# Graph network with two layers: eight groups of ids in one start load, five gather buffers for twenty groups, thirteen homes for the table's chunks, the branch before the raw rows

## The chip, the cores and the metric

The kernel runs on one core of a Trainium2 chip. The metric is the device time of one execution in microseconds, the median of several runs. Five engines work side by side and meet at semaphores: TensorE (PE; PEld is its weight load), VectorE (DVE), ScalarE (ACT), GpSimd (POOL) and SyncE (SP). SP, ACT and POOL issue DMAs; sixteen DMA engines carry them.

## The reference

Two layers of message passing over a graph of N = 6250 nodes and E = 106250 edges that are sorted by target node (`dst`):

```python
xs = s @ W_up0 / sqrt(32); xv = einsum('nmc,mk->nkc', v, W_up1) / sqrt(32)   # node table, 128 wide
emb = radial_embedding(edge_weight)                 # 8 numbers per edge
w   = silu(silu(emb @ mlp_w0 + b0) @ mlp_w1 + b1) @ mlp_w2 + b2              # 128 per edge
# four messages per edge from w, xs[src], xv[src] and the unit vector of edge_attr_3
msg = segment_sum(messages, dst); x = layernorm(x + (msg @ W_out) / 16)
# layer 2
h   = relu(x[src] @ mW1a + x[dst] @ mW1b + edge_attr_2 @ mW1c + mb1) @ mW2 + mb2
agg = segment_mean(h, dst); upd = relu([x, agg] @ uW1 + ub1) @ uW2 + ub2 + x
x   = layernorm(x + layernorm(upd) * gamma + beta)
```

## The kernel before

The edges are cut into NG = 104 groups of 1024, each of TPG = 8 tiles of 128 edges. In layer 1 every group goes through these steps:

- GpSimd gathers the table rows of the group's sources, `x_table[src]`, by eight indirect DMAs of 128 rows each (line 774). The row numbers come from a tile of ids, 8 KB per group, loaded by SP (line 580).
- SP loads the embedding `emb_in` in three DMAs (line 586). PE and ACT run the edge's small network (`first_layer` L1274, `second_layer` L1284 and L1289, `third_layer` L1297; ACT L981 and L975). DVE forms the messages `mid` (L1948 to L1962).
- PE sums messages by target with a one-hot matrix (L1329), and DVE adds the window into the accumulator `acc` (L1921).

PE's step n does the second layer of group n-1, the first layer of n, the third layer of n-1, and the sums of n-2. In even steps up to 22 it also spreads the lengths of a further piece of the embedding (`spread`, L1208), which ACT turns into exponentials and DVE splits in three parts (`split`, L1820 to L1827); SP stores them.

Each engine runs its own instruction list in order. The order around the change is this.

*Table.* Before layer 1 PE projects x in NC = 13 chunks of 512 nodes (`project`, L1220), ACT scales each chunk into an SBUF home (`stage_x`, L906) and stores it to `x_table` (L909). There are STAGES = 8 homes, in `mid`; from chunk 8 on ACT waits until earlier stores have landed. SP loads x in eight pieces (`load_x`, L502), then the weights (L523), the first eighth of `evec` (`rhat`), `dst_col`, `w_out`, and the split weights.

*Raw rows.* The table is ready late, so the first RAW = 2 groups are gathered from x itself, and PE, DVE and ACT project the gathered rows afterwards: `turn_raw` (L1241), `turn_copy` (L1852), `project_raw` (L1250) and ACT L919. GpSimd starts group RAW when `rel_ready` is set and all thirteen stores have landed (L761 and L762).

*Buffers.* Groups below RING_GROUPS = 12 use RING = 4 gather buffers: `gx0`, `gx1` and two parts of `x1T`. GpSimd's gather of group n waits there for the messages of group n-4; from group 14 on it waits for those of group n-2, with the two buffers `gx0` and `gx1`. Fourteen groups stand in straight-line code on GpSimd, the rest but two in a loop of two groups.

*Ids.* ACT loads the ids of groups 0 and 1 first of all. SP loads those of group n >= 2 at its step n, once the gather of group n-2 has landed, into one of two tiles.

*Branch.* A flag `gen_i` says whether some group needs a general path. DVE computes it from the targets (`gen_ready`), and every engine reads it and takes one of two branches: the loop of layer 1 stands in both. Before the change the branch comes after the raw rows' work. The branch not taken here is the general one.

*Clearing `acc`.* ACT clears one half (L884), DVE the other in two memsets, before `ranges_spread` (L1830) and between two `turn_copy` (L1856).

After layer 1 the last nodes are normalized, the tables of layer 2 are stored, and GpSimd gathers from `src_table` (L856) for 104 groups again.

## Time and profile before

| | us |
|---|---|
| median of three runs | 2184.56 (2180.17 to 2188.64) |
| the profiled execution | 2179.73 |
| its span (first to last instruction) | 2178.0 |
| GpSimd busy | 1587.2 (73%) |
| PE busy | 1609.6 (74%) |
| VectorE busy | 1319.5 (61%) |
| ScalarE busy | 537.1 (25%) |
| first gather of group 2 | 48.39 |
| last gather of layer 1 | 1080.72 |
| first gather of layer 2 | 1102.35 |

The page gives each engine's busy share over the whole span, and the chain of waits goes back from the last instruction to what released it at each step. "issue" is time in which an engine waited for nothing that the profile shows. A busy share below 100% does not say that an engine is free: GpSimd's 73% leave out the time between two indirect DMAs.

### The profile page before, as it was taken

Reading aid. Unit: us, or ns where it says so; the run is one execution under the profiler, and the core shown is the slowest. Engines: PE = TensorE matmul, PEld = TensorE weight load, DVE = VectorE, ACT = ScalarE, POOL = GpSimd, SP = SyncE. Lnnn points to the kernel's source line nnn. Section 1 sums busy time; section 2 is a strip of 40 time slices with the busy share of each in tenths; the row PEclk is TensorE's granted clock in tenths of the full one; section 3 lists DMA queues with packets and bytes.
Section 4 is the critical chain, followed back from the end, with each engine's and each line's share of the span. In section 5 each row is a group of like instructions: output and inputs, shape, how many; then the busy total and the mean of one; then the engine's idle time right before and its main releaser. Section 6 shows DMA issues by size and latency. Waiting matters only on the chain.

```text
span 2178.0 us, 33595 instructions
## 1 busy us (share of the span) xinstructions
PE 1609.6 (74%) x10597; PEld 1359.8 (62%) x10699; DVE 1319.5 (61%) x2134; ACT 537.1 (25%) x676; POOL 1587.2 (73%) x1675
## 2 busy tenths in 40 slices
PE   5998878878788778888856656776666676776676
PEld 4776666766677667767745656665555555665565
DVE  5988776666676676666734335455455455455567
ACT  4333322222222222222222212222221221222222
POOL 4777777777777777777667777777777777777774
PEclk8999999999999999999978787787887887887787
DMA  7333322222222222323222222222222222222221
GB/s 223 96 98 89 85 72 81 79 64 82 78 67 81 78 67 78 81 77 80 79 60 62 60 60 63 59 65 66 59 66 64 60 65 64 60 65 66 65 63 51
DMA packets 156137, 162.23 MB, mean 74 GB/s; under 512 B 62227, under 2 KB 127463, under 8 KB 155935
## 3 DMA queue, kind: packets, MB, share of 16 engines
q0 software_dynamic: 53184, 109.03, 19.0%
q1 hardware_dynamic: 71711, 36.95, 6.0%
q10 hardware_dynamic: 31168, 15.30, 2.4%
q8 instruction: 42, 0.69, 0.1%
q14 instruction: 32, 0.26, 0.0%
HBM read 142.35 MB, written 18.76 MB: 74 GB/s over the span
## 4 chain that ended last, share of the span: by engine, by line
POOL 52%; issue 26%; PE 7%; DVE 6%; DMA 6%; ACT 1%; DVEq 1%; POOLq 1%; ACTq 0%; SPq 0%
POOL gx L856 33%; POOL gx L774 18%; DMA gx<-x_table,ids 4%; PE ps L1329 2%; PE ps L1297 2%; DVE mid L1957 2%; POOL x1T L774 1%; DVEq L1917 1%; PE ps L1289 1%; DVE mid L1962 1%; DVE mid L1959 1%; DVE dot L1954 1%; ACT hid L975 0%; DVE mid L1950 0%; DMA x_table<-mid 0%
## 5 line engine op out<-in xcount | busy, mean ns | idle before, releaser
L856 POOL DMA_INDIRECT gx<-src_table,ids x831 | 790.6, 951 | 270.2 <-issue 264.4
L774 POOL DMA_INDIRECT gx<-x_table,ids x767 | 727.6, 949 | 245.6 <-issue 228.6
L1329 PE MATMUL ps<-onehot,mid 128*128 128x128 f32 x3324 | 395.9, 278 | 2.1 <-DVE acc L1921 1.2
L1329 PEld LDWEIGHTS ps<-onehot,mid 128*128 128x128 f32 x3324 | 388.1, 195 | 8.6 <-issue 5.8
L1297 PE MATMUL ps<-w,hid 128*128 128x128 f32 x1664 | 245.1, 310 | 178.6 <-DMA emb_in<-emb_d 111.9
L2246 DVE TENSOR_TENSOR mid<-ps,gx 128x1024 f32<-128x1024 f32 x103 | 126.1, 1224 | 357.3 <-DMA gx<-src_table,ids 355.7
L1555 PEld LDWEIGHTS ps<-bwin,onehot_t 128*128 128x128 f32 x1648 | 296.0, 278 | 57.1 <-issue 57.1
L1542 PE MATMUL ps<-rel_in,ones_bf 1*128 1x512 bf16 x208 | 76.5, 453 | 332.9 <-DMA rel_in<-rel_d 275.8
L1555 PE MATMUL ps<-bwin,onehot_t 128*128 128x128 f32 x1648 | 322.0, 375 | 0.0
L1297 PEld LDWEIGHTS ps<-w,hid 128*128 128x128 f32 x1664 | 238.4, 224 | 46.9 <-ACT hid L975 43.9
L1895 DVE TENSOR_TENSOR onehot<-ps,rel 128x1024 f32<-128x1024 f32 x208 | 252.9, 1216 | 0.1
L1948 DVE TENSOR_TENSOR prod<-gx,ps 128x768 f32<-128x768 f32 (+1 forms) x99 | 93.5, 944 | 259.3 <-DMA gx<-x_table,ids 259.1
L1586 PEld LDWEIGHTS ps<-onehot,hrelu 128*128 128x128 f32 x1632 | 232.2, 226 | 6.6 <-issue 5.3
L1586 PE MATMUL ps<-onehot,hrelu 128*128 128x128 f32 x1632 | 234.2, 305 | 0.0
L1542 PEld LDWEIGHTS ps<-rel_in,ones_bf 1*128 1x128 bf16 x208 | 12.0, 96 | 350.8 <-issue 250.5
L1110 ACT CAST onehot_b<-onehot 128x1024 bf16<-128x1024 f32 x103 | 107.6, 1045 | 420.1 <-DVE onehot L1895 407.9
L1112 ACT ACTIVATE hrelu<-mid 128x1024 f32<-128x1024 f32 x103 | 108.9, 1057 | 374.1 <-DVE mid L2246 369.5
L975 ACT ACTIVATE hid<-ps,b 128x512 f32<-128x512 f32 x104 | 71.5, 687 | 484.8 <-PE ps L1289 484.8
L2234 DVE TENSOR_SCALAR onehot_t<-ps,iota_p 125x1024 f32<-125x1024 f32 x104 | 132.0, 1270 | 96.2 <-PE ps L1542 96.1
L1274 PEld LDWEIGHTS ps<-emb_in,w_all 128*128 128x128 bf16 x104 | 10.2, 98 | 204.5 <-DMA emb_in<-emb_d 151.5
L1921 DVE TENSOR_TENSOR acc<-acc,ps 128x256 f32 x205 | 85.2, 415 | 69.4 <-issue 28.3
L1289 PE MATMUL ps<-hid,w 128*128 128x512 f32 x208 | 118.0, 649 | 1.0 <-ACT hid L981 1.0
(243 smaller groups left out, 1586.1 us busy)
## 6 DMA issues: line engine op xcount, KB each, us to landing
gx<-src_table,ids POOLq DMA_INDIRECT x831, 2.5
gx<-x_table,ids POOLq DMA_INDIRECT x767, 2.5
emb_in<-emb_d SPq DMA_DIRECT2D x208, 48.0 KB
bwin<-dst_table SPq DMA_DIRECT2D x104, 62.5 KB
emb_d<-onehot_t SPq DMA_DIRECT2D x39, 128.0 KB
x_table<-mid ACTq DMA_DIRECT2D x13, 256.0 KB
emb_in<-emb_d SPq DMA_DIRECT2D x104, 32.0 KB
ids<-in_ids SPq DMA_DIRECT2D x206, 8.0 KB, 1.6
```

Source lines behind the costliest of these rows:

```text
L774: pool.indirect_dma_start(out=rows[:, t, :], out_offset=None, in_=table, in_offset=bass.IndirectOffsetOnAxis(ap=ids[s][:, t:t + 1], axis=0 ...
L856: pool.indirect_dma_start(out=gx[s][:, t, :], out_offset=None, in_=src_table, in_offset=bass.IndirectOffsetOnAxis(ap=ids[s][:, t:t + 1], a ...
L1110: act.copy(onehot_b[s][:], onehot[s][:])
L1112: act.activation(hrelu[s][:], sums[s], ACT.Relu).then_inc(relu_done, 1)
L1289: pe.matmul(ps[:, 1, :], w1[:], hid[s][:, 0, :], start=True, stop=True).then_inc(h2_mm, 1)
L1297: mm = pe.matmul(ps[:, 2 + 2 * s + h, t * F:t * F + F], hid[s][:, 1, t * P:t * P + P], w2[:, h, :], start=False, stop=(t == 3))
L1329: mm = pe.matmul(outs[c], mid[s][:, t, c * F:c * F + F], onehot[s][:, t, :], start=(t == 0), stop=(t == stop - 1))
L1555: mm = pe.matmul(ps[:, 2 * o + t // 4, col:col + F], onehot_t[o][:, t * P:t * P + P], bwin[o][:], start=True, stop=True)
L1586: mm = pe.matmul(ps[:, 4, c * W:c * W + W], hrelu[s][:, t, :] if c == 0 else ones_bf[:], onehot[s][:, t, :] if c == 0 else onehot_b[s][:, ...
L1895: return dve.tensor_tensor(onehot[s][:], along(ps[:, bank, 0:W], 1, TPG), along(rel[:, bass.ds(n * TPG, TPG)], 2, W), ALU.is_equal)
L2234: dve.tensor_scalar(onehot_t[s][0:WR, :], ps[0:WR, 6:8, :].rearrange("p b e -> p (b e)"), iota_p[0:WR, 0:1], None, ALU.is_equal).then_inc( ...
L2246: add = dve.tensor_tensor(sums[o], pre, gx[o][:], ALU.add)
```

## The change

- Ids: eight slots. ACT loads those of groups 0 to 3 first of all and those of groups 4 to 7 after its two `w_up` pieces. SP loads group n+4 at step n for groups 8 to 21, each into slot `group % 8`; from group 22 on, group n at step n into slots 0 and 1 as before.
- Gather buffers: RING = 5 for groups below 20; the fifth is a third part of `x1T`. The semaphore of the fifth is `gathered_h`, whose counts for the last group are raised by FINAL.
- Table chunks: thirteen homes (`mid`, `onehot[0]`, `onehot_b`, `prod`) and no wait for stores in `stage_x`.
- SP's order: eight of the small weight loads before the last two pieces of x; the large piece of `evec` at step 2 instead of step 1.
- The branch on `gen_i` comes before the raw rows' work, which is now a function `begin()` at the head of both branches, on ACT, PE and DVE.
- The memsets of `acc` stand early on DVE, before its wait for the lengths; DVE's wait for the stores of the table is ahead of `prepare` in step 0.

The diff, without the hunks that only rename `ids[s][:]` or add FINAL:

```diff
 RANGE_BANK = 6
-RING, RING_GROUPS, RAW = 4, 12, 2
+RING, RING_GROUPS, RAW = 5, 20, 2
+IDS, IDS_AHEAD, IDS_GROUPS = 8, 4, RING_GROUPS + 2
 RAW_TURNS, RAW_OUTS = (0, 1, 3, 5), (2, 4, 6, 7)
-RING_LATE = RING_GROUPS // RING * GROUP // TPG
+RING_LATE = (RING_GROUPS // 2 - RING_GROUPS // RING) * GROUP // TPG
 X_LOADS = ((0, 1), (1, 1), (2, 2), (4, 2), (6, 2), (8, 1), (9, 2), (11, 2))
-STAGES = 8
...
         mid_flat = [flat(mid[s]) for s in range(2)]
+        ids = [ids_all[:, k, :] for k in range(IDS)]
+        ids_start = a["ids"][0:IDS * P, :].rearrange("(g p) c -> p g c", p=P)
         xt_stage = [quad(mid_flat[s // 4][:, (s % 4) * 512:(s % 4) * 512 + 512])
-                    for s in range(STAGES)]
+                    for s in range(8)] + [
+            quad(flat(onehot[0])[:, 0:512]), quad(flat(onehot[0])[:, 512:1024]),
+            quad(flat(onehot_b[0]).bitcast(F32)), quad(flat(onehot_b[1]).bitcast(F32)),
+            quad(prod[:].rearrange("p t c k -> p (t c k)")[:, 0:512])]
+        assert len(xt_stage) == NC
...
             x1T[:, k * GROUP:(k + 1) * GROUP].rearrange("p (t f) -> p t f", f=F)
-            for k in range(2)]
+            for k in range(RING - 2)]
             return ring[n % RING] if isinstance(n, int) and n < RING_GROUPS else gx[s]
+        def ids_of(n, s):
+            return ids[n % IDS] if isinstance(n, int) and n < IDS_GROUPS else ids[s]
...
                 k = n % RING
-                return (gathered_ring[k - 2] if k >= 2 else gathered[k]), 128 * (n // RING) + 128
+                sems = (*gathered, *gathered_ring, gathered_h)
+                return sems[k], 128 * (n // RING) + 128
             return gathered[s], 128 * r + (128 - RING_LATE)
+        FINAL = RING_GROUPS // RING * 128
...
             sp.dma_start(w0[NB:2 * NB, HID:P], a["mlp_w0"]).then_inc(w0_in, 16)
-            for k in range(3, len(X_LOADS)):
+            for k in range(3, 6):
-            sp.wait_ge(cleared, 6)
-            load(w_raw[0:32, 0:32], a["w_up0"])
-            for c in range(3):
-                load(w_raw[32 + c:P:3, 32 + 32 * c:64 + 32 * c], a["w_up1"])
-            for h in range(2):
+            def load_half(h):
                 load(b1[rows, :], a["mlp_b1"].unsqueeze(1))
+            sp.wait_ge(cleared, 6)
+            load(w_raw[0:32, 0:32], a["w_up0"])
+            for c in range(3):
+                load(w_raw[32 + c:P:3, 32 + 32 * c:64 + 32 * c], a["w_up1"])
+            load_half(0)
+            for k in range(6, len(X_LOADS)):
+                load_x(k)
+            load_half(1)
...
                     sp.wait_ge(emb_stored[k % 2], 48 * last(max(n // 2, 1), 2, k % 2))
+                early = isinstance(n, int) and n < IDS_GROUPS
+                if early and IDS <= n + IDS_AHEAD < IDS_GROUPS:
+                    m = n + IDS_AHEAD
+                    sp.wait_ge(*landed(m - IDS, s, r))
+                    sp.wait_ge(ids_loaded[s], 16 * (m // 2) + 16 - 8 * IDS)
+                    sp.dma_start(ids_of(m, s), a["ids"][m * P:m * P + P, :]).then_inc(
+                        ids_loaded[s], 16)
+                if not early:
+                    sp.wait_ge(*landed(n - 2, s, r - 1))
+                    sp.dma_start(ids[s], a["ids"][bass.ds(n * P, P), :]).then_inc(
+                        ids_loaded[s], 16)
                 if live(n - 2, NG):
-                    sp.wait_ge(*landed(n - 2, s, r - 1))
-                    sp.dma_start(ids[s][:], a["ids"][bass.ds(n * P, P), :]).then_inc(
-                        ids_loaded[s], 16)
...
                     sp.dma_start(rel_d, rel_row_b).then_inc(rel_out, 16)
+                if isinstance(n, int) and n == 2:
...
                         pool.wait_ge(xt_stored[k], 16 * last(NC, 4, k))
-                pool.wait_ge(ids_loaded[s], 16 * r + 16)
+                if not isinstance(n, int) or n >= IDS:
+                    pool.wait_ge(ids_loaded[s], 16 * r + (16 - 8 * IDS + 16))
+                elif n % (IDS // 2) == 0:
+                    pool.wait_ge(ids_loaded[n // (IDS // 2)], 16)
...
                         out=rows[:, t, :], out_offset=None, in_=table,
-                        in_offset=bass.IndirectOffsetOnAxis(ap=ids[s][:, t:t + 1], axis=0),
+                        in_offset=bass.IndirectOffsetOnAxis(ap=ids_of(n, s)[:, t:t + 1], axis=0),
...
-            for k in range(2):
-                act.dma_start(ids[k][:], a["ids"][k * P:k * P + P, :]).then_inc(
+            def load_ids(k):
+                part = slice(k * IDS // 2, k * IDS // 2 + IDS // 2)
+                act.dma_start(ids_all[:, part, :], ids_start[:, part, :]).then_inc(
                     ids_loaded[k], 16)
+            load_ids(0)
                               a["w_up1"]).then_inc(late_in, 16)
+            load_ids(1)
...
             def stage_x(n):
-                s = n % STAGES
                 act.wait_ge(xt_mm, n + 1)
-                if n >= STAGES:
-                    act.wait_ge(xt_stored[n % 4], 16 * (n // 4))
-                act.activation(xt_stage[s], quad(ps[:, n % 4, :]), ACT.Copy,
+                act.activation(xt_stage[n], quad(ps[:, n % 4, :]), ACT.Copy,
                 act.wait_ge(xt_staged, n + 1)
-                act.dma_start(x_table_rows[:, n * 4:n * 4 + 4, :], xt_stage[s]).then_inc(
+                act.dma_start(x_table_rows[:, n * 4:n * 4 + 4, :], xt_stage[n]).then_inc(
...
             embed(1, 1)
-            for j in range(2 * RAW):
-                act.wait_ge(xt_mm, NC + RAW_OUTS[j] + 1)
-                act.activation(ring[j // 2][:, j % 2 * 4:j % 2 * 4 + 4, :],
-                               quad(ps[:, 4 + j % 2, :]), ACT.Copy,
-                               scale=1.0 / MUL ** 0.5).then_inc(xt_staged, 1)
-            act.wait_ge(norm_sq, 1)
-            act.activation(norm[:, 0:UNIT_T], norm[:, 0:UNIT_T], ACT.Sqrt).then_inc(norm_ready, 1)
+            def begin():
+                for j in range(2 * RAW):
+                    act.wait_ge(xt_mm, NC + RAW_OUTS[j] + 1)
+                    act.activation(ring[j // 2][:, j % 2 * 4:j % 2 * 4 + 4, :],
+                                   quad(ps[:, 4 + j % 2, :]), ACT.Copy,
+                                   scale=1.0 / MUL ** 0.5).then_inc(xt_staged, 1)
+                act.wait_ge(norm_sq, 1)
+                act.activation(norm[:, 0:UNIT_T], norm[:, 0:UNIT_T], ACT.Sqrt).then_inc(
+                    norm_ready, 1)
+                act.wait_ge(weights_in, 16 * N_WEIGHTS)
...
             with act.If(general == 1):
+                begin()
             with act.Else():
+                begin()
...
-            pe.wait_ge(weights_in, 16 * N_WEIGHTS)
-            pe.wait_ge(xt_staged, NC)
-            pe.wait_ge(emb_sqd, EMB_AHEAD)
-            turn_raw(0)
-            for j in range(2 * RAW):
-                if j + 1 < 2 * RAW:
-                    turn_raw(j + 1)
-                project_raw(j)
-            pe.wait_ge(w0_placed, 16 * N_COMBOS)
-            pe.wait_ge(consts, 1)
-            pe.wait_ge(bias_in, 64)
+            def begin():
+                pe.wait_ge(weights_in, 16 * N_WEIGHTS)
+                pe.wait_ge(xt_staged, NC)
+                pe.wait_ge(emb_sqd, EMB_AHEAD)
+                turn_raw(0)
+                for j in range(2 * RAW):
+                    if j + 1 < 2 * RAW:
+                        turn_raw(j + 1)
+                    project_raw(j)
+                pe.wait_ge(w0_placed, 16 * N_COMBOS)
+                pe.wait_ge(consts, 1)
+                pe.wait_ge(bias_in, 64)
...
             with pe.If(general == 1):
+                begin()
             with pe.Else():
+                begin()
...
             dve.memset(eps[:], LN_EPS)
+            for half in (slice(0, NP // 2), slice(NP // 2, NP)):
+                dve.memset(acc[:, 1, half], 0.0).then_inc(acc_cleared, 1)
...
-            dve.memset(acc[:, 1, 0:NP // 2], 0.0).then_inc(acc_cleared, 1)
...
-            turn_copy(0)
-            turn_copy(1)
-            dve.memset(acc[:, 1, NP // 2:NP], 0.0).then_inc(acc_cleared, 1)
-            turn_copy(2)
-            turn_copy(3)
...
-            dve.wait_ge(evec_in, 16)
-            dve.wait_ge(xt_mm, 9)
-            squares(0)
-            dve.wait_ge(dcol_in, 16)
-            dve.tensor_copy(dcol[:], dcol_i).then_inc(dprep, 1)
-            dve.wait_ge(dprep, 11)
-            dve.tensor_tensor(rel[:].rearrange("p (g t) -> p g t", t=TPG),
-                              dcol[:].rearrange("p (g t) -> p g t", t=TPG),
-                              along(base_all, 2, TPG), ALU.subtract).then_inc(dprep, 1)
-            dve.wait_ge(dprep, 12)
+            def begin():
+                dve.wait_ge(evec_in, 16)
+                dve.wait_ge(xt_mm, 9)
+                squares(0)
+                for j in range(2 * RAW):
+                    turn_copy(j)
+                    if j == 1:
+                        dve.wait_ge(dcol_in, 16)
+                        dve.tensor_copy(dcol[:], dcol_i).then_inc(dprep, 1)
+                dve.wait_ge(dprep, 11)
+                dve.tensor_tensor(rel[:].rearrange("p (g t) -> p g t", t=TPG),
+                                  dcol[:].rearrange("p (g t) -> p g t", t=TPG),
+                                  along(base_all, 2, TPG), ALU.subtract).then_inc(dprep, 1)
+                dve.wait_ge(dprep, 12)
...
                             dve.wait_ge(acc_cleared, 3)
+                            for k in range(4):
+                                dve.wait_ge(xt_stored[k], 16 * last(NC, 4, k))
                             dve.wait_ge(gathered[s], 128 * r + 16 * HALF_T - RING_LATE)
-                            dve.wait_ge(gathered_h, 16 * (LAST_T - HALF_T))
+                            dve.wait_ge(gathered_h, FINAL + 16 * (LAST_T - HALF_T))
                                 dve.wait_ge(xt_staged, NC + 2 * n + 2)
-                            if isinstance(n, int) and n == 0:
-                                for k in range(4):
-                                    dve.wait_ge(xt_stored[k], 16 * last(NC, 4, k))
...
             with dve.If(general == 1):
+                begin()
             with dve.Else():
+                begin()
```

## Rows read from the trace of the kernel before

**Rows 1.** The page: the chain that ended last, by engine.

```profile
POOL 52%; issue 26%; PE 7%; DVE 6%; DMA 6%; ACT 1%; DVEq 1%; POOLq 1%; ACTq 0%; SPq 0%
```

**Rows 2.** Waits of VectorE, 900 to 950: total us, times, longest.

```profile
DVE prod L1948 <- DMA gx<-x_table,ids: 18.9, 5, 4.1
```

**Rows 3.** The chain in order of time: start us, us, what.

```profile
23.38 8.14 DMA x_table<-mid
...
939.82 2.48 DMA gx<-x_table,ids
```

**Rows 4.** GpSimd's timeline: start us, us, engine, line, operation [idle before <- releaser].

```profile
7.36 1.12 POOL L774 DMA_INDIRECT gx<-in_x_rows,ids  x1 [0.17 <-issue]
...
23.58 0.94 POOL L774 DMA_INDIRECT gx<-in_x_rows,ids  x1 [0.30 <-issue]
...
26.07 1.85 POOL L774 DMA_INDIRECT gx<-in_x_rows,ids  x1 [0.30 <-issue]
...
48.39 0.94 POOL L774 DMA_INDIRECT x1T<-x_table,ids  x1 [19.22 <-DMA ids<-in_ids]
...
149.36 0.94 POOL L774 DMA_INDIRECT gx<-x_table,ids  x1 [0.30 <-issue]
...
250.07 0.95 POOL L774 DMA_INDIRECT gx<-x_table,ids  x1 [0.30 <-issue]
...
293.56 0.94 POOL L774 DMA_INDIRECT gx<-x_table,ids  x1 [2.18 <-issue]
```

**Rows 5.** ScalarE's timeline, 20 to 49 us.

```profile
20.16 0.37 ACTq L909 DMA_DIRECT2D x_table<-mid  x1
...
22.75 0.60 ACT L906 ACTIVATE mid<-ps 128x512 f32<-128x512 f32 x1 [0.54 <-ACT mid L906]
...
25.60 0.60 ACT L906 ACTIVATE mid<-ps 128x512 f32<-128x512 f32 x1 [2.25 <-DMA x_table<-mid]
...
32.23 0.37 ACTq L909 DMA_DIRECT2D x_table<-mid  x1
...
48.02 1.28 ACT L981 ACT_TABLE_LOAD   x1 [3.40 <-issue]
```

**Rows 6.** VectorE's timeline, 9 to 127 us.

```profile
9.98 0.69 DVE L1737 TENSOR_SCALAR x1T<-x1n 104x1024 f32<-104x1024 f32 x1 [6.04 <-DMA x1n<-in_lengths]
...
22.51 2.83 DVE L1830 MEMSET acc<- 128x3328 f32 x1 [0.45 <-issue]
...
25.96 0.81 DVE L1843 TENSOR_SCALAR x1T<-x1T,gen_col 104x1024 bf16<-104x1024 f32 x1
...
126.47 0.41 DVE L1962 TENSOR_TENSOR mid<-ps,dot 128x256 f32<-128x256 f32 x1
```

**Rows 7.** Stretches: us, busy us (instructions) per engine, PE clock, DMA share, GB/s.

```profile
22.00:24.00 2.00, 2.00 (x20) 2.00 (x19) 1.55 (x2) 0.81 (x2) 1.39 (x3) 1.00 1.07 230
...
34.00:36.00 2.00, 2.00 (x10) 1.67 (x9) 1.12 (x2) 0.00 (x0) 0.00 (x0) 0.50 0.29 87
...
300.00:500.00 200.00, 162.27 (x1116) 139.49 (x1133) 130.82 (x213) 45.32 (x66) 149.42 (x158) 0.91 0.28 75
```

**Rows 8.** SP's timeline of DMA issues, 40 to 42 us.

```profile
40.43 0.37 SPq L595 DMA_DIRECT2D rhat<-in_evec  x1
...
41.31 0.42 SPq L580 DMA_DIRECT2D ids<-in_ids  x1
```

**Rows 9.** DMA issues by line: count, KB each, median us to landing.

```profile
rhat<-in_evec SPq DMA_DIRECT2D x1, 1092.0 KB, 6.8
```

**Rows 10.** PE's timeline, 24 to 139 us.

```profile
24.46 1.88 PE L1208 MATMUL ps<-x1n,x1T 104*128 104x512 f32 x4
...
48.07 1.03 PE L1284 MATMUL ps<-b2p,ones_bf 3*128 3x512 bf16 x2 [5.69 <-issue]
...
68.00 2.05 PE L1297 MATMUL ps<-w,hid 128*128 128x128 f32 x16 [0.78 <-ACT hid L975]
...
138.81 2.05 PE L1297 MATMUL ps<-w,hid 128*128 128x128 f32 x16 [0.78 <-ACT hid L975]
```

More of the change, by code:

```diff
@@ L2123, in _ @@
             dve.wait_ge(consts, 1)
+            dve.wait_ge(gen_ready, 1)
             general = dve.value_load(gen_i[0:1, 0:1], min_val=0, max_val=1)
```

11 lines of the change are left out of this document (5 added, 6 removed).

## The prediction

> **What bounds the kernel now.** I read the chain of waits first, then who waits for whom late in layer 1, then the first 110 us instruction by instruction. The chain is 52% GpSimd and 26% "issue" [rows 1]. The "issue" is GpSimd's too: between two gathers it idles 0.30 us that no semaphore ends, so a gather of 0.94 us comes every 1.25 us and a group of eight every 10.0 us [rows 4]. VectorE idles for gathers even late in the layer, 18.9 us of the 50 from 900 on [rows 2], so an engine beside GpSimd sets nothing. From 951.86 on the chain lies on PE, but it gets there from a gather's landing at 939.82 [rows 3], and so it moves with GpSimd. To first order the kernel's time is the time at which GpSimd may start group 2 and go on without a stop, plus some 2,130 us that only shift.
>
> **The start, now.** The raw gathers (groups 0 and 1) end at 29.17; group 2 starts at 48.39 after 19.22 us of idle time that ids end [rows 4]. It needs rel_ready (VectorE's instruction at 25.96, over at 26.77 [rows 6]), thirteen table stores, and its ids. ScalarE issues the last store at 32.23 [rows 5]; the DMA engines' share from 34 to 36 is down to 0.29, from 1.07 at 22 to 24 [rows 7], so I estimate its landing at 35. SP issues the ids at 41.31, right behind the 1,092 KB of rhat at 40.43 [rows 8], which take 6.8 us to land [rows 9]: about 47.5 for both. So the ids are some 12.5 us later than the table.
>
> **Part 1, ids of eight groups at once.** Two loads of 32 KB at the head of ScalarE's queue stand for two of 8 KB; group 2's ids are there long before 29, and SP's queue (emb_in, rel_d, rhat, the late loads) is no longer in front of them. The w_up transfer stands behind one of the loads; what that delays is PE's first two chunks, and PE waits afterwards for x anyway: no cost. Ids of groups 8 to 21 are issued four steps ahead, behind a wait for landed(n-4) and the PE step before: 40 us ahead of GpSimd, never late. Alone, this starts group 2 at 35.5: 12.9 us.
>
> **Part 2, thirteen homes.** ScalarE idled 2.25 us before chunk 9 for a store, the first of four such waits up to the last chunk [rows 5]. Without them a chunk takes about 1.1 us (0.54 idle and 0.60 busy for chunk 8 at 22.75, a little less before it [rows 5]), so chunk 12 starts at 27.2 and its store issues at 27.8 for 32.23. PE keeps up: it goes on to spread(1) at 24.46 [rows 10], with all chunks projected. The x loads of chunks 9 to 12 fall behind eight small loads, which fill a pause of SP's queue; 0.3 us later, and wanted 5 us after they land. The uncertain term is the landing of the last store. Nearby: the store issued at 23.38 took 8.14 us [rows 3]; the one issued at 20.16 let ScalarE go at 25.60, 5.4 us later [rows 5]; the last, into a queue that had emptied, took an estimated 2.8. From 27.8 that gives 35.9, 33.2 or 30.6. I take 33.2, since the backlog is draining by then, and 0.3 to start: **group 2 at 33.5, 14.9 us earlier**; ends 30.9 and 36.2, i.e. 17.5 and 12.2.
>
> The Trainium skill (Trainium Kernel Development and Optimization, Key Constraints) says that DMAs of all queues run on the same 16 engines and that issuing from several saves only the issue time. By it the bytes decide, not the homes. The share of 1.07 agrees in part: that is rival (a).
>
> **Part 3, acc's memsets moved.** Two of 2.83 us [rows 6] go to 3.94, where VectorE idles 6.04 us until the lengths come at 9.98 [rows 6]: 3.94 + 5.66 = 9.6, hidden by 0.4. They leave 22.51, so gen_ready and rel_ready come 2.8 us earlier, and they leave the middle of the raw work. Unknown is what they do to GpSimd's selects and first gathers, now beside them. At 22.51 the memset had gathers of 0.94 beside it (the one at 23.58); the gather at 26.07, beside TENSOR_SCALAR and CAST, took 1.85 [rows 4, 6]. So 0; at worst GpSimd loses all 5.7 us, the raw gathers end at 34.9 and group 2 starts at 35.2, 1.7 us less gain.
>
> The Trainium skill (SBUF — State Buffer, the "DVE blocks DMA" trap) says that a VectorE operation that holds the shared port pair keeps GpSimd from writing descriptors. The gather at 26.07 agrees; of the memset the gather at 23.58 shows nothing of it. If it held for memsets the 1.7 us would be lost.
>
> **Part 4, the branch before the raw work.** Between raw work and layer 1 PE idles 5.69 us and ScalarE 3.40 us on "issue" alone [rows 5, 10]. Now the branch comes after spread(1), which ends at 26.3: PE could start the raw work at 26.3 + 5.7 = 32.0 instead of 33.6 (-1.6); about 0.8 goes with the memset that stood before turn_copy(2), and 3.4 with ScalarE's gap: 5.8 us earlier for the first messages. On the time by itself this is 0, GpSimd being the bound; it matters for the ring.
>
> **Part 5, five buffers for twenty groups.** In straight-line code GpSimd takes 10.1 us a group, (149.36 - 48.39)/10 [rows 4]; PE and VectorE, when gathers do not hold them, 8.85: (138.81 - 68.00)/8 [rows 10]. Their lag grows by 14.9 - 5.8 = 9.1 us and is worked off at 1.2 us a group, by group 17 or so. The tightest place is group 22, the first with two buffers again: GpSimd is there at 33.5 + 20 x 10.1 = 235 and wants messages of group 20. Those of group 8 end at 126.88 [rows 6]; twelve more at 8.85, less 5.8, is 227.3. **Seven us to spare: cost 0.** (With four buffers group 4 would have been held at 53.5 until 53.9 and group 14 after that still less in hand; with five the first check is group 5, at 64.) Eight more groups in straight line instead of the loop: 0.1 us each, +0.8. The loop has a gap of 1.9 us over the usual every 112 gathers, the first of six before the gather at 293.56 [rows 4], 96 gathers after the loop's start; with 640 for 704 gathers in the loop the sixth, 656 after it, is out: -1.9.
>
> **Part 6, rhat moved behind step 2's emb_in.** It passes at about 44 to 51, now beside gathers. Beside a full DMA the 16 raw gathers took 29.17 - 7.36 = 21.8 us instead of 20.0 [rows 4], 1.8 in 22; for 7 us +0.6. VectorE wants it after 60, and emb_in of step 3 behind it is wanted later still.
>
> **Sum.** -14.9 - 1.9 + 0.8 + 0.6 = -15.4 us. The end of layer 1, the change of layer and layer 2 are the same code and only shift. The profiled run itself took 2179.73 (span 2178.0 and 1.7 around it): 2164.3. The median shown, 2184.56, lies 4.8 above that run; keeping the distance, **2169.2**.
>
> **Rivals.** (a) *The stores are bound by the DMA engines' bytes.* For: share over 1 at 22 to 24. Against: the lulls while ScalarE held stores back. Group 2 at 36.2: sum -12.7, 2171.9. (b) *The ring holds GpSimd at group 22*, because PE's pace falls: all slip above 7 us is lost. PE's clock was 0.91 of 2.4 GHz over 300 to 500 [rows 7]; at that 8.85 becomes 9.7, messages(20) slip 17 us and 10 are lost: -5.4, 2179.2. Against: PE is not held up in the ring, and the dips follow pauses. (c) *Slower: the same place and mechanism, the clock at a mean of 0.85.* The pace is 10.4, the slip 31, so 24 us are lost: +8.6, 2193. It decides from a pace of 9.98 on (slip over 7 + 15.4 = 22.4), where group 22 starts no earlier than today's 250.07 [rows 4] less what the later terms give. No stretch so far, with PE busy, had it. (d) *Group 2 still waits*, for something that the ids hide now (a branch's code, late rel_ready), until 43: -5.9, 2178.7. (e) *Better:* the stores land in 2.8 us, -18.0, 2166.6.
>
> **Chances.** Forecast 0.58, (a) 0.18, (e) 0.07, (b) 0.07, (d) 0.06, (c) 0.04. A measurement of this kernel tells about 0.5% (11 us) from no change. (b) and (d) lie within that, (c) beyond it; of the other three, 0.83 together, I give 0.08 to "same", since -12.7 is close to 11 and the three runs before spread by 8.5 us: faster 0.75, same 0.21, slower 0.04. Range: the landing's ends are -3 and +3 on 2169, and with the spread of a median 2161 to 2177.5.
>
> **What would show it.** GpSimd's wait before its first L774 into x1T falls from 19.2 to 4 or 5 us and ends on a store, not on ids; ScalarE's waits for x_table vanish; PE's and ScalarE's gaps of "issue" lie before the raw work; GpSimd waits for no messages beyond 0.3 us up to group 23, and has five of the long gaps in layer 1. It is wrong if group 2 starts after 37, if GpSimd waits on mid near 230, or if its last gather of layer 1 (now 1080.72) comes earlier by clearly less than its group 2.

## The result and the profile after

| | before | after |
|---|---|---|
| median of five runs, us | 2181.87 (2179.07 to 2188.64) | 2168.94 (2166.74 to 2174.05) |
| ratio, 95% interval | | 0.9933 (0.9918 to 0.9947) |
| profiled execution / its span | 2179.73 / 2178.0 | 2174.05 / 2172.3 |
| first gather of group 2 | 48.39 | 37.00 |
| messages of group 0 done | 59.7 | 55.1 |
| first gather of group 22 | 250.07 | 238.97 |

The medians differ by 12.9 us (their quotient, 0.9941, lies inside the interval of the ratio, which is formed over the single runs). The forecast of 2169.2 was met, but two errors cancel in that (see below): group 2 starts 3.5 us later than forecast. The profiled execution of after is the slowest of its five, 5.1 us over their median; where that matters, a second one (e2 below) stands beside it.

The page of after, its head and its chain by engine [rows 1]:

```profile
span 2172.3 us, 33572 instructions
...
POOL 54%; issue 27%; DMA 6%; DVE 5%; PE 5%; DVEq 1%; ACT 1%; POOLq 1%; ACTq 0%; SPq 0%
...
L805 POOL DMA_INDIRECT gx<-x_table,ids_all x719 | 685.4, 953 | 228.7 <-issue 211.6
```

The chain is GpSimd's as before. GpSimd's timeline in after (answers to [rows 4]; start, us, operation, idle before it and who ended it):

```profile
7.36 1.12 POOL L805 DMA_INDIRECT gx<-in_x_rows,ids_all  x1 [0.17 <-issue]
...
24.00 1.50 POOL L805 DMA_INDIRECT gx<-in_x_rows,ids_all  x1 [0.30 <-issue]
...
28.49 0.94 POOL L805 DMA_INDIRECT gx<-in_x_rows,ids_all  x1 [0.30 <-issue]
...
37.00 0.94 POOL L805 DMA_INDIRECT x1T<-x_table,ids_all  x1 [7.57 <-DMA x_table<-prod]
...
57.23 0.95 POOL L805 DMA_INDIRECT x1T<-x_table,ids_all  x1 [0.30 <-issue]
...
238.97 0.95 POOL L805 DMA_INDIRECT gx<-x_table,ids_all  x1 [0.31 <-issue]
```

The wait before group 2 is 7.57 us instead of 19.22, and a table store ends it. After it GpSimd is held by nobody. Its waits from 50 to 260 us (total, times, longest) are the usual 0.3 us alone:

```profile
POOL x1T L805 <- issue: 26.2, 86, 0.3
POOL gx L805 <- issue: 24.7, 81, 0.3
```

### The profile page after: what moved, and what is told of

Read it like the earlier page. It is cut to its first block, busy times and chain, and to the rows that moved or that the text cites. A ratio compares the mean times of both kernels' runs of the same rounds, so it can differ in the third digit from the quotient of the medians.

```text
span 2172.3 us, 33572 instructions
## 1 busy us (share of the span) xinstructions
PE 1614.6 (74%) x10597; PEld 1362.8 (63%) x10699; DVE 1318.4 (61%) x2134; ACT 536.3 (25%) x676; POOL 1594.5 (73%) x1675
## 4 chain that ended last, share of the span: by engine, by line
POOL 54%; issue 27%; DMA 6%; DVE 5%; PE 5%; DVEq 1%; ACT 1%; POOLq 1%; ACTq 0%; SPq 0%
POOL gx L887 33%; POOL gx L805 17%; DMA gx<-x_table,ids_all 4%; POOL x1T L805 4%; PE ps L1366 2%; DVE mid L1994 1%; PE ps L1334 1%; DVEq L1954 1%; DVE mid L1999 1%; DVE mid L1996 0%; DMA x1n<-in_x_t 0%; DVE dot L1991 0%; DVE mid L1987 0%; POOLq L148 0%; DMA ids_all<-in_ids 0%
## 5 line engine op out<-in xcount | busy, mean ns | idle before, releaser
L887 POOL DMA_INDIRECT gx<-src_table,ids_all x831 | 793.5, 955 | 273.4 <-issue 265.9
L805 POOL DMA_INDIRECT gx<-x_table,ids_all x719 | 685.4, 953 | 228.7 <-issue 211.6
L1985 DVE TENSOR_TENSOR prod<-gx,ps 128x768 f32<-128x768 f32 (+1 forms) x93 | 87.7, 943 | 248.1 <-DMA gx<-x_table,ids_all 248.0
L1625 PE MATMUL ps<-onehot,hrelu 128*128 128x128 f32 x1632 | 234.7, 305 | 0.0
L1581 PEld LDWEIGHTS ps<-rel_in,ones_bf 1*128 1x128 bf16 x208 | 11.9, 95 | 349.9 <-issue 245.2
```

What stands on the lines that cost most here:

```text
L805: pool.indirect_dma_start(out=rows[:, t, :], out_offset=None, in_=table, in_offset=bass.IndirectOffsetOnAxis(ap=ids_of(n, s)[:, t:t + 1], ...
L887: pool.indirect_dma_start(out=gx[s][:, t, :], out_offset=None, in_=src_table, in_offset=bass.IndirectOffsetOnAxis(ap=ids[s][:, t:t + 1], a ...
L1625: mm = pe.matmul(ps[:, 4, c * W:c * W + W], hrelu[s][:, t, :] if c == 0 else ones_bf[:], onehot[s][:, t, :] if c == 0 else onehot_b[s][:, ...
```

## The experiments

Each kernel is one edit of before or after. The table gives medians, ratios to runs of the kernel before on the same chip, and three times of the profiled execution: T is the first gather of group 2 from the table, M the end of the messages of group 0, G the first gather of group 22. (In e12 group 2 is not gathered from the table, and T is the first gather of group 3.) The last column is the median less G.

| kernel | median | ratio (95%) | T | M | G | rest |
|---|---|---|---|---|---|---|
| before | 2181.87 | | 48.39 | 59.7 | 250.07 | 1931.8 |
| after | 2168.94 | 0.9933 (0.9918 to 0.9947) | 37.00 | 55.1 | 238.97 | 1930.0 |
| e1 before again | 2183.04 | 1.0002 (0.9992 to 1.0012) | 48.12 | 59.3 | 249.70 | 1933.3 |
| e2 after again | 2170.12 | 0.9950 (0.9934 to 0.9967) | 34.50 | 54.1 | 237.23 | 1932.9 |
| e3 ids alone | 2180.20 | 0.9990 (0.9981 to 1.0000) | 35.52 | 62.1 | 247.88 | 1932.3 |
| e4 eight homes | 2171.08 | 0.9952 (0.9935 to 0.9968) | 37.01 | 55.0 | 238.91 | 1932.2 |
| e5 four buffers | 2173.68 | 0.9953 (0.9937 to 0.9970) | 35.52 | 55.9 | 241.71 | 1932.0 |
| e6 branch late | 2170.91 | 0.9943 (0.9926 to 0.9959) | 35.91 | 57.5 | 237.94 | 1933.0 |
| e7 both of these | 2175.48 | 0.9966 (0.9952 to 0.9980) | 36.25 | 57.4 | 243.25 | 1932.2 |
| e8 evec, dst_col late | 2172.48 | 0.9950 (0.9934 to 0.9967) | 38.29 | 57.8 | 239.75 | 1932.7 |
| e9 ids loads split | 2168.22 | 0.9939 (0.9925 to 0.9952) | 35.56 | 53.7 | 237.11 | 1931.1 |
| e10 tail cleared | 2169.80 | 0.9944 (0.9929 to 0.9959) | 35.97 | 59.9 | 238.11 | 1931.7 |
| e11 e9 and e10 | 2169.08 | 0.9938 (0.9924 to 0.9951) | 35.60 | 57.8 | 237.32 | 1931.8 |
| e12 three raw groups | 2165.12 | 0.9915 (0.9901 to 0.9928) | 39.06 | 58.8 | 233.41 | 1931.7 |

The last column reads 1930.0 to 1933.3 in all fourteen, while G itself moves over 16.7 us. Nearly all that these kernels differ by is done before group 22; the rest shifts, but for one long gap of the loop (below). (For single executions the same difference runs from 1929.7 to 1935.5: one look at the total is worth 3 us either way. G differs by 0.4 us between the two traces of before and by 1.7 between those of after.)

### The two kernels again (e1, e2)

No edit.

> The kernel before, once more, for a second trace. If the interval between two gathers belongs to the kernel, it is 1249 ns again; if it belongs to the execution, it can be 1251 ns as in the trace of the changed kernel, and a span may differ by 2 or 3 us with nothing changed. Group 2 starts at 48.4 within 0.5 us; ratio 1.000 within 0.002.

> The changed kernel, once more. Theory A (the start of group 2 carries the whole gain): group 2 at 36 to 37, time 11 to 13 us below the kernel before. If ScalarE's stop of 1.9 us on issue before the store of chunk 11 was chance, it is gone and group 2 starts at 35.5; if it is the fetch of code at that place, it is there again.

Before repeats within its interval. After repeats too, but T is 34.50 here and 37.00 there with the same code, and so below the 36 to 37 (or 35.5) that I expected. ScalarE's stop is there again, with 1.38 us. T scatters, and what an edit does to it can be read only over several traces.

### The ids alone (e3)

Before, with the eight slots of ids and the two early loads, and nothing else of the change:

```diff
-            for k in range(2):
-                act.dma_start(ids[k][:], a["ids"][k * P:k * P + P, :])...
+            load_ids(0)
...
+            load_ids(1)
```

> The kernel before with part 1 alone (ids of eight groups at the head, later ones four steps ahead); eight homes, four buffers for twelve groups, the branch and the memsets where they were. Theory A: the last store lands near 35, so group 2 starts at 35.5 to 36; group 4 would start at 55.7 and is held by messages of group 0 until about 59.7: 4 us lost, and group 14 again by 0 to 2 us. Gain 7 to 9 us: 2173 to 2175. Rival (the stores need the thirteen homes to land early): group 2 at 38 or later and a gain of 5 or less. If the two waits of the ring cost nothing, the gain is 12.

T falls by 12.9 us, to 35.52; the median gains only 2.4 on before (2182.55 beside it) where 7 to 9 were expected, with an interval that ends at no change. GpSimd's timeline in e3 shows where the rest went:

```profile
62.84 1.13 POOL L792 DMA_INDIRECT gx<-x_table,ids_all  x1 [7.28 <-DVE mid L1984]
...
165.84 1.06 POOL L792 DMA_INDIRECT gx<-x_table,ids_all  x1 [2.03 <-DVE mid L1984]
```

With four buffers the gather of group 4 wants the messages of group 0, done at 62.1, and is held for 7.0 us over the usual; group 14, the first with two buffers, for 1.7 more. From T to G GpSimd takes 212.36 us for before's 201.68: 10.7 of the 12.9 are given back. (Of these the two waits make 8.7, and a gap of 1.56 us on "issue" before the second gather of group 14 makes 1.3.) The messages are this late because the work ahead of them is untouched. VectorE's timeline in e3 shows the memset and PE's shows the branch:

```profile
36.89 2.83 DVE L1878 MEMSET acc<- 128x3328 f32 x1 [0.64 <-issue]
```

```profile
49.15 1.03 PE L1306 MATMUL ps<-b2p,ones_bf 3*128 3x512 bf16 x2 [6.78 <-issue]
```

So the ids are what moves T, and they are worth next to nothing until somebody makes group 0's messages earlier or the ring longer.

### Homes, buffers and branch undone one at a time (e4 to e7)

e4 is after with eight homes and the waits for stores; e5 is after with four buffers up to group 12; e6 is after with `begin()` back ahead of the branch; e7 is e5 and e6.

```diff
e4
+                if n >= 8:
+                    act.wait_ge(xt_stored[n % 4], 16 * (n // 4))
-                act.activation(xt_stage[n],
+                act.activation(xt_stage[n % 8],
e5
-RING, RING_GROUPS, RAW = 5, 20, 2
+RING, RING_GROUPS, RAW = 4, 12, 2
-        FINAL = RING_GROUPS // RING * 128
+        FINAL = 0
e6 (on ACT, PE and DVE)
+            begin()
             ...wait_ge(gen_ready, 1)
...
             with ....If(general == 1):
-                begin()
```

> The changed kernel with eight homes for the chunks and ScalarE's waits for stores from chunk 8 on. Rival (a) of the prediction, that the DMA engines' bytes set the end of the stores: group 2 starts at 36 to 37.5 as with thirteen homes, time within 1 us of the changed kernel. If thirteen homes do work, group 2 starts 2 to 4 us later (39 to 41) and the time is as much longer.

> The changed kernel with four gather buffers for twelve groups; all else as changed. Theory A (GpSimd is the bound, a buffer matters only where the messages are later than GpSimd): group 4 starts 20.2 us after group 2, at 55 to 57, and messages of group 0 are ready at 54 to 55: no stop. Group 14 would start at 156 to 158 and messages of group 12 are ready at 157 to 158: 0 to 1.5 us. One more long gap of the loop (1.9) against eight groups less in straight line (0.8). Time 1 to 2.5 us over the changed kernel. Rival (five buffers are what gives the gain): 5 us or more over it.

> The changed kernel with the branch after the raw work, as before; five buffers for twenty groups. Theory A: first messages at 59.5 to 62 instead of 54 to 55, and nothing lost: group 5 starts at 65 to 67, and group 22 at 236 to 238 against messages of group 20 at 233 to 236. Time equal to the changed kernel within 1 us. Rival (the earlier branch gives its 5.8 us to the kernel): 3 to 6 us over it.

> Both undone: four buffers for twelve groups and the branch after the raw work. Theory A (ring and branch cover one another): group 4 is held from 55 to 57 until 60 to 62, and group 14 until about 163 to 165, where messages of group 12 end: 7 us lost in all by group 14, and 1.1 more for the loop. Time 7 to 9 us over the changed kernel, so more than the losses of the two runs with one of them undone put together (1 to 3.5). Rival (the parts add up): the sum of those two.

**Homes.** ScalarE's timeline in e4 has the wait again, 2.28 us, and the last store is issued 1.0 us later than in after:

```profile
26.27 0.60 ACT L940 ACTIVATE mid<-ps 128x512 f32<-128x512 f32 x1 [2.28 <-DMA x_table<-mid]
...
31.77 0.37 ACTq L943 DMA_DIRECT2D x_table<-mid  x1
```

Yet T is 37.01, after's 37.00, and the median is 1.0 above e2's 2170.12, with intervals that overlap nearly whole. The thirteen homes bring nothing that these runs can tell. As T differs by 2.5 us between two traces of after, they could not tell an effect of a microsecond or two either.

**Buffers.** e5 has after's early messages, 55.9, and four buffers. GpSimd's waits from 40 to 165 us and two rows of its timeline:

```profile
POOL gx L805 <- DVE mid L1999: 3.5, 2, 2.0
```

```profile
159.73 1.06 POOL L805 DMA_INDIRECT gx<-x_table,ids_all  x1 [2.04 <-DVE mid L1999]
...
162.35 0.95 POOL L805 DMA_INDIRECT gx<-x_table,ids_all  x1 [1.56 <-issue]
```

Two short stops for messages, at groups 4 and 14, and an "issue" gap behind the second: T to G is 206.19 instead of after's 201.97, and the median is 3.6 above e2, more than the expected 1 to 2.5. Group 4 costs 1.1 us over the usual gap (the prediction had 0.4), and group 14 with its two stops costs more, 3.0. The stop at group 14 is 2.03 or 2.04 us in e3, e5 and e7 alike, though group 4 had been held there for 7.3, 1.4 and 2.3. In all three group 4 starts 0.75 us after the end of the messages of group 0, and the messages of group 12 end 103.0 to 103.1 us after those of group 0. So once group 4 has had to wait at all, group 14 finds the same messages late by the same time.

**Branch.** Late in after's order it costs 0.8 us (e6 against e2), which is nothing that can be told, though M comes 3.4 us later. With four buffers it costs 1.8 (e7 against e5). PE stands 4.97 us at the branch in e6:

```profile
46.57 1.03 PE L1320 MATMUL ps<-b2p,ones_bf 3*128 3x512 bf16 x2 [4.97 <-issue]
```

I had expected 7 to 9 us of loss in e7 and measured 5.4 against e2. The losses of e5 and e6 put together are 4.4, so these runs do not tell a ring and a branch that cover one another from parts that simply add up: 1.0 us is no more than medians of the same code can differ by. M was only 57.4, since the raw work now starts before the branch. The step from e3 to e7, which holds the memsets, the homes and SP's new order, is 4.7 us in median and in M: from 62.1 to 57.4. The memset of 2.83 us that stood among the raw copies can be the larger part; that step was not taken apart.

### What sets the landing of the last store (e8 to e11)

T is the landing of the last table store. Three kernels move other bytes away from it: e8 loads the first eighth of `evec` and `dst_col` behind the weight copies; e10 and e11 let SP store the first piece of the embedding and load `dst_col` only when all table stores have landed. e9 and e11 load at the head of ScalarE's queue the ids of groups 0 and 1 alone, and those of 2 to 7 behind the store of chunk 8.

```diff
e9
-                part = slice(k * IDS // 2, k * IDS // 2 + IDS // 2)
+                part = slice(0, 2) if k == 0 else slice(2, IDS)
-            load_ids(1)
+                if n == 8:
+                    load_ids(1)
e10
+            for k in range(4):
+                sp.wait_ge(xt_stored[k], 16 * last(NC, 4, k))
             store_emb(0)
+            sp.dma_start(dcol_i, a["dst_col"]).then_inc(dcol_in, 16)
```

> The changed kernel with the first eighth of evec and dst_col (572 KB) loaded after the eight small copies of the split weights instead of before w_out: at 28 to 29 us instead of 17.5. Theory (the bytes before the last store set its landing): 572 KB at some 290 KB per us are 2 us, so the last store lands 1.5 to 2 us earlier and group 2 starts at 33 to 35; VectorE's first work in the branch is 2 to 3 us later, which the ring hides; time 1 to 2 us under the changed kernel. Rival (the loads only fill another gap, or ScalarE's issue sets the end): group 2 at 34.5 to 37 as before, time equal.

> The changed kernel, but ScalarE's first ids load carries groups 0 and 1 only, and those of groups 2 to 7 come behind the store of chunk 8. Theory B (the eight groups' ids, 64 bytes per piece, hold up the first loads of x): in eight traces with them PE got chunk 2 at 11.9 to 12.9 us, in two without at 10.7 and 11.1. So here chunk 2 at about 11, the last store 1.3 us earlier, group 2 at 33.5 to 35.5 (now 34.5 to 37.0) and the time 1 to 1.5 us under the changed kernel. Rival (chance, or the small weight loads that now stand before the last pieces of x): chunk 2 at 12 or later and the time the same.

> The changed kernel, but SP waits for the landing of all thirteen stores and only then stores the first piece of the embedding (393 KB) and loads dst_col (416 KB). Theory C (bytes beside the last stores hold up their landing): 800 KB at some 300 KB per us are out of the way, the last store lands 2.5 to 3.5 us after its issue as in the kernel before, instead of 5 to 6, so group 2 starts at 32.5 to 34.5; the first messages come at 56 to 59, which five buffers hide; time 1 to 3 us under the changed kernel. Rival (the landing is set by the stores themselves): group 2 at 34.5 to 37, time equal, or longer if the messages become too late for group 22.

> Both of these edits. Theories B and C: group 2 at 31 to 33.5 and the time 2.5 to 4 us under the changed kernel, if the ring hides the later messages (group 20's at 231 to 234 against group 22 at 233 to 236). If the ring no longer hides them, GpSimd waits 1 to 3 us at group 22 and the gain stops at 1 us.

GpSimd's first gather from the table in e8, e9 and e11:

```profile
38.29 0.94 POOL L805 DMA_INDIRECT x1T<-x_table,ids_all  x1 [8.96 <-DMA x_table<-prod]
```

```profile
35.56 0.94 POOL L805 DMA_INDIRECT x1T<-x_table,ids_all  x1 [6.97 <-DMA x_table<-prod]
```

```profile
35.60 0.94 POOL L807 DMA_INDIRECT x1T<-x_table,ids_all  x1 [6.68 <-DMA x_table<-prod]
```

e9 and e8 were expected to start group 2 at 33.5 to 35.5 and 33 to 35, e10 at 32.5 to 34.5 and e11 at 31 to 33.5. None falls below e2's 34.50, and none is faster than after by more than the scatter. Clearing the tail (e10) gives 35.97 and costs M 5.8 us against e2's 54.1, with `dst_col` behind the stores; e8 is worse than e2 on T and M. Splitting the ids shows its effect at the head: x's third load is with PE at 11.38 instead of 12.84 (11.86 in e2). PE's timelines of after and of e9:

```profile
12.84 3.43 PE L1257 MATMUL ps<-w_up,x1n 128*128 128x128 f32 x16 [3.66 <-DMA x1n<-in_x_t]
```

```profile
11.38 2.87 PE L1258 MATMUL ps<-w_up,x1n 128*128 128x128 f32 x14 [2.94 <-DMA x1n<-in_x_t]
```

and the DMA engines moved 408 GB/s from 10 to 12 us in e9 where they moved 298 in after at the same share. (Stretch, engines' busy time, PE clock, DMA share, GB/s; after first, then e9.)

```profile
10.00:12.00 2.00, 0.00 (x0) 0.00 (x0) 1.24 (x2) 0.94 (x2) 1.65 (x2) 1.00 1.03 298
```

```profile
10.00:12.00 2.00, 0.62 (x5) 0.63 (x6) 1.97 (x3) 0.60 (x1) 1.66 (x2) 0.98 1.04 408
```

But T stays at 35.56, and e9's median of 2168.22 cannot be told from after's. Nor is e9 a clean test of the tail, as its 48 KB of ids now stand in ScalarE's queue just ahead of the last four stores. In the eleven traces with early ids and two raw groups T lies between 34.50 and 38.29, median 35.9, whatever is done to homes, order and head. I could not bring it down, and which transfer sets it is left open.

One rival stands untested, and it is part of the change: the early branch. A store counts as landed when sixteen increments of its semaphore have come. The packed traces have these one by one, and also the DMA transfers of the kind "instruction", which bring code. From the issue of the last store to its last increment it takes 3.8 to 6.3 us in the nine kernels with the early branch (5.5 in after, 4.5 in e2) and 2.6 to 4.4 in the five with the late one (3.4 in before, 2.9 in e1, 2.6 in e3, 3.6 in e6, 4.4 in e7). In after thirteen increments are in by 34.26, the fifteenth comes at 34.96 and the last at 36.26; in e3 the last four come from 34.70 to 34.78. Each kernel with the early branch has one or more instruction transfers of 8 or 16 KB beside the end of its last store (in after three, between 33.77 and 34.87); with the late branch none lies between 29 us and the landing. So the code that the early branch brings in may hold up single parts of the last store. That is not shown: e6's T of 35.91 is no lower, with its last store issued only at 31.54.

### A third raw group (e12)

If T can't be moved, GpSimd's 7 us ahead of it can be used: one more group is gathered from x itself, and projected afterwards.

```diff
-RING, RING_GROUPS, RAW = 5, 20, 2
+RING, RING_GROUPS, RAW = 5, 20, 3
-RAW_TURNS, RAW_OUTS = (0, 1, 3, 5), (2, 4, 6, 7)
+RAW_TURNS, RAW_OUTS = (0, 1, 3, 5, 7, 9), (2, 4, 6, 8, 10, 11)
```

> The changed kernel with three raw groups instead of two: group 2 too is gathered from x, at 29 us instead of behind the table at 34.5 to 38.3, and PE, VectorE and ScalarE project it before layer 1 (2 more halves). Theory A (the time is GpSimd's start plus a constant, as long as the ring hides the rest): GpSimd goes from group 1 to group 3 without a stop, 6 us earlier than now. The first messages wait for the third raw group (landed at 41.5) and come at 57.5 to 60 instead of 54 to 55; group 5 then starts at 60 and may wait 0 to 1 us, and group 22 would start at 231 and waits until messages of group 20 at 232 to 235: 1 to 4 us lost. Time 2 to 5.5 us under the changed kernel, 2164.5 to 2168. If nothing is lost, 6 under it. Rival (something else than the start ties the layer, or the ring is used up): no gain.

2165.12, ratio 0.9915 (0.9901 to 0.9928): the fastest kernel of the study, 5.0 us below e2, whose interval (0.9934 to 0.9967) lies wholly above; that of after's first comparison (0.9918 to 0.9947) overlaps a little. Its five runs (2164.24 to 2165.45) all lie below every run of the other kernels, the lowest of which took 2166.69. GpSimd's timeline in e12:

```profile
29.07 0.94 POOL L805 DMA_INDIRECT x1T<-in_x_rows,ids_all  x1 [0.30 <-issue]
...
39.06 0.94 POOL L805 DMA_INDIRECT x1T<-x_table,ids_all  x1 [0.30 <-issue]
...
59.05 0.94 POOL L805 DMA_INDIRECT gx<-x_table,ids_all  x1 [0.32 <-DVE mid L1999]
...
233.41 1.02 POOL L805 DMA_INDIRECT gx<-x_table,ids_all  x1 [3.00 <-DVE mid L1999]
```

Group 2 starts at 29.07 without any wait, and group 3 at 39.06 finds the table there. The price is two more halves of raw rows for PE, VectorE and ScalarE to project, and M is 58.8, 4.7 later than e2's. Group 5 comes through by a hair (0.32, a wait for messages that is no longer than the usual gap), and at group 22 the ring holds GpSimd for 2.7 us over the usual 0.3. That is the wait of rival (b), seen here for the first time, but not with its cause: PE's clock was full (1.00 from 58 to 234 us), and the messages are late by the third raw group. Without this wait 233.41 would be 230.7. A ring one or two groups longer might have them; it was not tried.

## Why the prediction was right, and where it was not

**What bounds it.** Right. Time follows GpSimd's position at group 22 over fourteen traces and 16.7 us of range, and the chain's shares hardly changed (GpSimd and "issue" 54% and 27%, before 52% and 26%).

**Ids: the mechanism right, the worth alone wrong.** 12.9 us earlier alone was forecast for T, and e3 gives 48.39 - 35.52 = 12.9. The prediction does not say that this would be lost without the ring. It priced the ring only within the whole change, where it wrote of four buffers that group 4 would be held "at 53.5 until 53.9". In e3, with messages at 62.1, that place and group 14 cost 10.0 of the 10.7 us given back. The 12.9 us of this change therefore belong to ids and ring together, with the early messages that let the ring work: the sum "12.9 for part 1, cost 0 for part 5" adds up, but it is no list of what each part is worth.

**The w_up transfer and the start of x: a step that failed.** "PE waits afterwards for x anyway: no cost" overlooked that x waits as well. x's third load reached PE at 12.84, and at 11.09 in before. It comes between 11.9 and 12.9 in the ten traces of kernels with eight groups of ids at the head and at 10.67 in e1; e3, which has the ids and not SP's new order, has 12.36. With six of the eight taken away it is 11.38 in e9 and 12.17 in e11. From 10 to 12 the DMA engines are as busy as ever (share 1.03) and move 298 GB/s, where e9 moves 408 and before 404; over all traces it is 272 to 373 with eight groups at the head and 393 to 410 without. The two ids loads are small in bytes and consist of 64-byte rows; that the small rows are the reason is likely and was not tested. In the profiled pair x came 1.75 us later, and 0.8 to 1.8 later than in before over all ten.

**Homes: the largest wrong term.** Store issue at 27.8, landing at 33.2 and T at 33.5 were forecast. ScalarE's timeline in after [rows 5]:

```profile
14.95 0.60 ACT L938 ACTIVATE mid<-ps 128x512 f32<-128x512 f32 x1 [3.54 <-PE ps L1257]
...
24.38 0.60 ACT L938 ACTIVATE onehot<-ps 128x512 f32<-128x512 f32 x1 [0.44 <-ACT mid L938]
...
27.53 0.60 ACT L938 ACTIVATE onehot_b<-ps 128x512 f32<-128x512 f32 x1 [0.44 <-ACT onehot_b L938]
28.16 1.91 ACTq L941 DMA_DIRECT2D x_table<-onehot_b  x1
30.11 0.60 ACT L938 ACTIVATE prod<-ps 128x512 f32<-128x512 f32 x1 [1.99 <-issue]
30.74 0.37 ACTq L941 DMA_DIRECT2D x_table<-prod  x1
```

The waits for x_table are gone and a chunk takes 1.05 us (27.53 less 24.38, three chunks), as forecast. Two things put the last issue at 30.74: the late x, and 1.91 us in an issue that takes 0.37 elsewhere. e2 has the second too:

```profile
27.23 1.38 ACTq L941 DMA_DIRECT2D x_table<-onehot_b  x1
...
29.27 0.53 ACTq L941 DMA_DIRECT2D x_table<-prod  x1
```

and e8 has it twice (1.31 and 1.11 us). It stands in straight-line code. I take it for the load of ScalarE's next instructions, and the packed traces speak for that: of the twelve such stops over 0.8 us in fourteen traces, ten end 0.41 to 0.61 us after a 16 KB transfer of the kind "instruction" ends. In after and e2 two such transfers overlap (27.43 to 28.60 and 28.06 to 30.12 in after), and there the end cannot be assigned. No run took the fetch away, so it is not proved. Then the landing: the last store's counter was complete at 36.3, 5.5 us after the issue, and in e2 at 33.8, after 4.5. Before's last store had taken 3.4 (to 35.6; 2.9 in e1, to 33.1), where I had estimated 2.8 and a landing at 35. The forecast took 5.4 for after, and that was about right.

So in the profiled pair the issue moved by 1.5 us instead of 4.4, and the landing not at all: 35.6 and 33.1 in the two traces of before, 36.3 and 33.8 in those of after. Stretches of before, then of after, show what there was to gain:

```profile
28.00:30.00 2.00, 0.00 (x0) 0.00 (x0) 0.99 (x2) 0.60 (x1) 0.94 (x1) 1.00 0.79 227
30.00:32.00 2.00, 0.00 (x0) 0.00 (x0) 0.00 (x0) 0.99 (x2) 0.00 (x0) 0.77 0.67 202
32.00:34.00 2.00, 0.41 (x2) 0.44 (x3) 0.00 (x0) 1.52 (x3) 0.00 (x0) 0.50 1.11 356
```

```profile
28.00:30.00 2.00, 0.10 (x1) 0.00 (x0) 0.00 (x0) 0.12 (x1) 1.13 (x2) 1.00 1.10 311
30.00:32.00 2.00, 0.00 (x0) 0.00 (x0) 0.00 (x0) 1.41 (x3) 0.00 (x0) 1.00 0.98 286
...
34.00:36.00 2.00, 1.42 (x6) 1.43 (x7) 1.62 (x3) 0.00 (x0) 0.00 (x0) 0.50 0.17 51
```

Before's engines had lulls from 28 to 32, but small ones: 2 us x (1 - 0.79) and 2 us x (1 - 0.67) make 1.1 us. That is the most that homes could win as long as the same bytes have to pass at the same rate, and after fills these lulls (1.10 and 0.98). This speaks for rival (a), given 0.18; its gain of 12.7 is close to the measured 12.9, its 36.2 for group 2 lies among the eleven measured, and the forecast's 33.5 below all of them. That e4's eight homes change neither T nor time by more than the scatter is the case for it. The trace agrees here with what the Trainium skill (Trainium Kernel Development and Optimization, Key Constraints) says of 16 engines shared by all queues. It isn't all of it, though: after's engines are nearly idle in the mean (0.17) from 34 on, while GpSimd still waits until 37.00 for the last of sixteen parts, and e8 and e10 took bytes away without any gain.

**Memsets.** Cost 0 on GpSimd was right, by other numbers. VectorE's timeline in after:

```profile
4.58 2.83 DVE L1776 MEMSET acc<- 128x3328 f32 x1 [0.64 <-issue]
8.05 2.83 DVE L1776 MEMSET acc<- 128x3328 f32 x1 [0.64 <-issue]
11.65 0.69 DVE L1778 TENSOR_SCALAR x1T<-x1n 104x1024 f32<-104x1024 f32 x1 [0.76 <-DMA x1n<-in_lengths]
```

They were to follow each other and end at 9.6, 0.4 before the lengths. They stand 0.64 us apart from their neighbours and end at 10.88; the lengths come at 11.65, late like x, so they hide the memsets still. GpSimd's first gather starts at 7.36 in both kernels. The slow gathers stand beside other operations (the one at 24.00 with 1.50 us), as the prediction read at 26.07 [rows 4]. The loss of 1.7 us that the rule of the Trainium skill (SBUF — State Buffer, the "DVE blocks DMA" trap) would have meant, had it held for memsets, is not there.

**Branch.** Forecast: PE at the raw work at 32.0, M at 53.9, worth 0 on the time. Measured: 32.09, then 55.1 (54.1 in e2), and 0.8 us (e6). PE's timeline in after; the wait at 32.09 is booked to ScalarE:

```profile
32.09 1.26 PE L1278 MATMUL ps<-ident,gx 128*128 128x128 f32 x8 [3.99 <-ACT hrelu L928]
...
46.16 1.79 PE L1326 MATMUL ps<-hid,w 128*128 128x512 f32 x2 [3.54 <-ACT hid L1017]
```

The gap of "issue" before layer 1 [rows 10] is gone, and the matmul at 46.16 waits 3.54 us for ScalarE's hid instead. In e6 the gap is back at 4.97 us.

**Ring and loop.** GpSimd was never held in after, so cost 0 was right, but what was left at group 22 was 4.3 us and not 7. The messages of group 20 ended at 234.7 in after instead of 227.3. The prediction carried them on at PE's pace; but between 180 and 235 us VectorE waits 8.6 us for gathers again, so the messages have caught up and follow GpSimd. M does not matter by then: messages of group 20 end 4.3 us before G in after, e2, e4, e8, e9 and e11, whose M runs from 53.7 to 57.8. PE's clock, the condition of (b) and (c), stood at the full 2.4 GHz through the ring:

```profile
50.00:234.00 184.00, 164.91 (x1098) 128.01 (x1116) 161.25 (x256) 67.22 (x84) 139.49 (x147) 1.00 0.34 94
```

The sixth long gap less, priced at -1.9, came out as -0.9: from G to the last gather of layer 1 it is 830.4 us in the mean with five gaps (829.4 to 832.1) and 831.35 with six, a difference smaller than that spread. Eight groups more in straight line (+0.8) and rhat (+0.6) both fall between T and G, together +1.4. There the eight kernels with five buffers and two raw groups take 201.94 us in the mean and the two traces of before 201.63, so +0.3. Neither was measured by itself. Ring, loop and rhat together are then -0.6, where the forecast had -0.5.

**The sum.** -14.9 for T, -1.1 for ring and loop, +0.6 for rhat. In the profiled pair T moved by -11.4, in the pair of repeats by -13.6. The medians give -12.9 (2181.87 to 2168.94) and, by e1 and e2, also -12.9. The forecast hit 2169.2 with -15.4 because it was counted from the median of three, 2184.56, and the median of five is 2.7 lower. The level of before was too high by that and the gain too large by 2.5, and the two cancelled. That the median came out to 0.3 us is luck; that the gain came out within 2.5 of 15.4 is the part that the prediction earned. Its mis-sized term is part 2, the landing: 33.5 for T, measured 37.00 and 34.50. Rivals (b), (c), (d) and (e) fell: no wait in the ring, the clock full, group 2's wait ended by a store, and a landing of 5.5 us (4.5 in e2) rather than 2.8.

## What to carry to other kernels

An engine freed from one wait only gains what the buffers behind it can hold: price a removed start wait together with the first place where the freed engine comes round to its own output (here group 4), or the parts of a change look worthless one by one, or worth everything. Before shortening the issue of a transfer, look at the DMA engines' share in that stretch and at the scatter of the landing: with the share near 1 here, whatever the homes bought stayed within a scatter of 2.5 us, and the better use of the engine that waits is other work it can do meanwhile, as the third raw group. And find the one event after which every run is the same (group 22 here); the same code differed there by 0.4 and 1.7 us, so a difference of 3 us can be read from a single trace, where the total of one execution is worth 3 us either way.

## What was not expected of the hardware

- With 64 KB of ids in rows of 64 bytes at the head of a queue, a 512 KB load of another queue arrived 1.75 us later in the profiled pair: the engines' share from 10 to 12 us was 1.03 and 1.02, with 298 GB/s moved instead of 404. It rests on e3, e9 and the kernels without these loads; e11's 12.17 fits it less well, and the size of the rows was not varied.
- Straight-line code on ScalarE stopped for 0.8 to 1.9 us in the issue of a DMA (28.16 in after, 27.23 in e2, twice in e8). Ten of twelve such stops end 0.41 to 0.61 us after a 16 KB instruction transfer, which points to the fetch of code.
- The last of a store's sixteen increments can come well after the rest: 36.26 in after, with the fifteenth at 34.96, while the engines' share from 34 to 36 us was 0.17. The mean share does not show it.
- PE stands 4.5 to 6.8 us on "issue" behind the branch (4.46 in e7, 4.97 in e6, 6.78 in e3, 5.69 in [rows 10]). The Trainium skill (Runtime: NRT & Kernel Launch, Instruction fetch mechanics) says that a taken branch to code that is not at hand must wait for its fetch; the place agrees, the price is this case's.
- The same code started group 2 at 37.00 and at 34.50.
